# The bias of the output product: added by GpSimd in SBUF, or by VectorE on the way out of PSUM

## The edit

The four copies out of PSUM leave ScalarE's list, and the four bias additions leave GpSimd's. In their place VectorE's list has four additions that read the product in PSUM and the bias in SBUF and write `y_sb`; they stand on the beats of the product (5, 5, 6, 6), ahead of that beat's statistics and row maxima. A PSUM bank is now left when VectorE's addition is done. The stage of the last sequence does the same work as before.

```diff
 # scalar_program
-            def take_y(b, j):
-                e.wait_ge(wo_done, 4 * b + j + 1)
-                e.activation(y_sb[:, 2 * j:2 * j + 2, :],
-                             bank_of(y_taken, 4 * b + j + 1).rearrange("p (u e) -> p u e", u=2),
-                             ACT.Copy).then_inc(y_taken, 1)
...
-                            if j == WO[i]:
-                                take_y(b, i)
 # vector_program
+            def take_y(b, i):
+                rows = slice(2 * i, 2 * i + 2)
+                e.wait_ge(wo_done, 4 * b + i + 1)
+                e.tensor_tensor(y_sb[:, rows, :], bank_of(y_taken, 4 * b + i + 1).rearrange("p (u e) -> p u e", u=2),
+                                bo[:, :].unsqueeze(1).to_broadcast([P, 2, E]), ALU.add).then_inc(y_taken, 1)
+
             def stats_y(b, i):
-                e.wait_ge(y_done, 4 * b + i + 1)
+                e.wait_ge(y_taken, 4 * b + i + 1)
                 row_stats(1, lambda t: y_sb[:, t, :], 2 * i, 2 * i + 2)
...
                         for i in range(4):
+                            if j == WO[i]:
+                                take_y(b, i)
+                        for i in range(4):
                             if j == STATS1[i]:
                                 stats_y(b, i)
 # gpsimd_program
-            def add_bias(b, j):
-                rows = slice(2 * j, 2 * j + 2)
-                e.wait_ge(y_taken, 4 * b + j + 1)
-                e.tensor_tensor(y_sb[:, rows, :], y_sb[:, rows, :], bo[:, :].unsqueeze(1).to_broadcast([P, 2, E]),
-                                ALU.add).then_inc(y_done, 1)
...
-                        for i in range(4):
-                            if j == WO[i]:
-                                add_bias(b, i)
```

More of the change, by code:

```diff
@@ L198, in attention_ffn_program @@
         const_pool, pool_step, max_cut = sem("const_pool"), sem("pool_step"), sem("max_cut")
-        rest_done, low_done, y_done, added1 = sem("rest_done"), sem("low_done"), sem("y_done"), sem("added1")
+        rest_done, low_done, added1 = sem("rest_done"), sem("low_done"), sem("added1")
         shift_ready, last_added = sem("shift_ready"), sem("last_added")
```

## The computation

```python
def attention(x, Wq, Wk, Wv, Wo, bo):            # x: (16, 1024, 256), 16 heads of 8
    left = x[..., :128]
    q, k, v = ((left @ W.T).reshape(N, S, 16, 8) for W in (Wq, Wk, Wv))
    att = softmax(einsum('nqhd,nkhd->nqkh', q, k) / 4, axis=2)
    return einsum('nqkh,nkhd->nqhd', att, v).reshape(N, S, 128) @ Wo.T + bo

def coupling_ffn(x, ...):
    gf = global_net(x.mean(axis=1))              # three small layers
    out = x
    for _ in range(3):
        tf = coupling_net(out)                   # 256 -> 256 -> 128 -> 64 -> 1, gelu between, sigmoid last
        coupling = 0.1 + adaptive_range * (0.7 * gf + 0.3 * tf - 0.5) * 2.0
        out = out + coupling * twist(out)        # quarters swapped and negated
    return out

x = x + layernorm(attention(layernorm(x), ...))
x = x + layernorm(coupling_ffn(layernorm(x), ...))
```

## Where the time went without the edit

| | before |
|---|---|
| median of three runs | 3401.14 us |
| the profiled execution, its own time | 3397.87 us |
| its span | 3396.1 us |
| granted TensorE clock, mean share of full | 0.985 |
| TensorE busy | 3225.2 us (95%) |
| VectorE busy | 2962.9 us (87%) |
| ScalarE busy | 2873.4 us (85%) |
| GpSimd busy | 974.5 us (29%) |
| chain that ended last | PE 61%, DVE 18%, ACT 9%, issue 4%, POOL 4% |

### Its profile

One profiled execution on the slowest core, in us unless ns is written; L12 is line 12 of the kernel. 1 busy time (PEld: TensorE's weight loads), 2 busy tenths in 40 slices (PEclk: granted clock), 3 DMA queues, 4 the chain that ended last, 5 costly groups with the idle time before them and its releaser, 6 DMA issues.

```text
span 3396.1 us, 56586 instructions
## 1 busy us (share of the span) xinstructions
PE 3225.2 (95%) x19712; PEld 942.6 (28%) x19712; DVE 2962.9 (87%) x5517; ACT 2873.4 (85%) x3812; POOL 974.5 (29%) x1382
## 2 busy tenths in 40 slices
PE   6989999999999999999999999999999999999987
PEld 2222232322323232232322323232232322323223
DVE  7999989898898988989888898988989888898943
ACT  3868979798897979979798897989979798896975
POOL 5012060421505124060421505124060421504015
PEclk7998999999999999999999999999999999999999
DMA  3111111121111112121121111112121121111001
GB/s 89 26 42 43 32 50 33 43 50 43 50 31 50 43 39 54 32 62 32 45 48 45 50 31 47 46 39 54 32 62 32 45 48 45 38 31 51 8 23 38
DMA packets 97500, 144.76 MB, mean 43 GB/s; under 512 B 49472, under 2 KB 60096, under 8 KB 89408
## 3 DMA queue, kind: packets, MB, share of 16 engines
q1 hardware_dynamic: 93520, 123.83, 13.8%
q0 software_dynamic: 3696, 17.31, 2.8%
HBM read 34.61 MB, written 32.51 MB: 20 GB/s over the span
## 4 chain that ended last, share of the span: by engine, by line
PE 61%; DVE 18%; ACT 9%; issue 4%; POOL 4%; SPq 3%; DMA 1%; DVEq 0%; POOLq 0%; ACTq 0%
PE heads_ps L514 24%; PE ring_ps L481 14%; DVE max_parts L974 12%; PE scoresT_ps L499 11%; PE scoresT_ps L602 5%; ACT p_sb L719 4%; DVE stats L985 3%; POOL y_sb L1257 2%; PE scoresT_ps L607 2%; ACT headsT L728 1%; SPq L346 1%; DVE moments L995 1%; POOL rstd L1243 1%; ACT state L790 1%; SPq L321 1%
## 5 line engine op out<-in xcount | busy, mean ns | idle before, releaser
L974 DVE TENSOR_REDUCE max_parts<-ring_ps 128x1 f32<-128x512 f32 x3744 | 2368.5, 683 | 229.2 <-PE ring_ps L481 169.3
L719 ACT ACTIVATE p_sb<-scoresT_ps 128x1024 f32<-128x1024 f32 x2048 | 1970.4, 1024 | 81.3 <-PE scoresT_ps L499 57.4
L481 PE MATMUL ring_ps<-k_rows,q_rows 48*128 48x512 bf16 x3744 | 1085.9, 384 | 33.0 <-DVE max_parts L974 23.6
L514 PE MATMUL heads_ps<-p_sb,v_sb 128*9 128x512 f32 x8192 | 1071.3, 595 | 18.0 <-ACT headsT L728 11.9
L499 PE MATMUL scoresT_ps<-q_rows,k_rows 51*128 51x512 bf16 x4096 | 1021.0, 383 | 7.1 <-ACT p_sb L719 4.3
L481 PEld LDWEIGHTS ring_ps<-k_rows,q_rows 48*128 48x128 bf16 x3744 | 265.4, 94 | 1352.0 <-DVE max_parts L974 1240.7
L1235 POOL CAST max_wide<-max_all 128x16 bf16<-128x16 f32 x128 | 25.1, 196 | 1744.5 <-DVE max_all L980 1744.5
L602 PE MATMUL scoresT_ps<-state,w 128*128 128x512 f32 x732 | 365.9, 623 | 13.0 <-DVE state L1038 12.1
L830 ACT ACTIVATE p_sb<-scoresT_ps,b 128x512 f32<-128x512 f32 x180 | 123.7, 687 | 195.5 <-PE scoresT_ps L602 194.6
L499 PEld LDWEIGHTS scoresT_ps<-q_rows,k_rows 51*128 51x128 bf16 x4096 | 206.7, 93 | 224.5 <-ACT p_sb L719 211.4
L514 PEld LDWEIGHTS heads_ps<-p_sb,v_sb 128*9 128x9 f32 x8192 | 124.3, 88 | 288.5 <-issue 278.1
(11 more groups left out here) (198 smaller groups left out, 2705.0 us busy)
## 6 DMA issues: line engine op xcount, KB each, us to landing
q_rows<-parts SPq DMA_DIRECT2D x744, 32.0 KB
k_rows<-parts SPq DMA_DIRECT2D x744, 32.0 KB
x_sb<-in_x SPq DMA_DIRECT2D x16, 1024.0 KB, 4.9
x_in<-in_x SPq DMA_DIRECT2D x15, 1024.0 KB, 5.4
out<-x_sb SPq DMA_DIRECT2D x15, 1024.0 KB, 3.9
out<-x_in POOLq DMA_DIRECT2D x15, 1024.0 KB, 7.9
q_rows<-max_rows SPq DMA_DIRECT2D x512, 3.0 KB
feat_h<-headsT SPq DMA_DIRECT2D x512, 16.0 KB
```

Source lines behind the costliest of these rows:

```text
L481: e.matmul(ring_bank(max_taken, u + 1), q_rows[rows, slot, pair, h * BANK + qb * P:h * BANK + (qb + 1) * P], k_rows[rows, slot, pair, kh * ...
L514: m = e.matmul(heads_ps[32 * j:32 * j + DH + 1, :], v_sb[:, b % 2, kb, 4 * (group % NG) + j, 0:DH + 1], p_sb[:, n % 2, j, :], start=(kb == ...
L719: e.activation(p_sb[:, n % 2, 2 * two:2 * two + 2, :].rearrange("p h n -> p (h n)"), scoresT_ps[:, (2 - 2 * two) * BANK:(4 - 2 * two) * BA ...
L974: e.tensor_reduce(max_parts[:, gi % 2, kh, col:col + 1], bank_of(max_taken, u + 1), AX.X, ALU.max).then_inc(max_taken, 1)
```

## A guess before measuring

VectorE's exit from beat 7 was taken to bound each stage: 3.3 to 3.5 us replace 3.14 us, 0.2 to 0.4 us later, 3 to 6 us over 15 stages; less small gains, +3 us gives 3404 us, range 3393 to 3411.

## On the chip

About level: a run takes 0.16% less time than it did.

The changed kernel takes 3398.99 us (median of 20 runs, 3393.39 to 3400.64), the kernel before 3402.11 us beside it (20 runs, 3396.95 to 3410.35). The ratio is 0.9984, with a 95% interval of 0.9977 to 0.9991: faster by 0.16%, where 3404 us and slightly slower had been forecast.

What follows compares the result with a forecast made beforehand.

Steps and rivals of the forecast that it cites:

- two sums of over 3 us: VectorE, beats 5 to 7 of each coupling stage: 3.3 to 3.5 us added against 3.14 us of idle time removed.
- Where the time is decided: Beats 5 to 7 of each coupling stage: what counts is when VectorE, busy 13.97 of 14.00 us, leaves beat 7.
- What was added: VectorE, beats 5 to 7: four additions, 2.71 us, plus new waits for output products, 0.6 to 0.8 us.
- What was removed: VectorE, beats 5 to 7: 3.14 us of idle time per stage goes with ScalarE's copies and GpSimd's additions.
- the freer GpSimd: GpSimd's state update can move forward; with PSUM banks released earlier, this gives a little back.
- Where the idle time came from: VectorE's waits per stage: 0.93 + 0.48 + 0.50 us for GpSimd's additions, 1.23 us ahead of a row maximum.
- The other side as it was put: Copies and additions were the chain, VectorE's additions fit its idle time, earlier banks spare TensorE 0.7 us per stage: 3391 us.
- PSUM banks are left earlier: TensorE, each stage: gives a little back; on the opposing case, spares some 0.7 us.

## Afterwards

### Why the prediction was wrong

The forecast was 3404 us, slightly slower; measured were 3398.99 us against 3402.11 us, ratio 0.9984 (0.9977 to 0.9991). The number lay in the range, the direction was wrong. That it came so close is partly luck, as two sums of over 3 us were set against each other and the smaller one lacked two terms.

**Where the time is decided: right.** The prediction said that the stage's length hangs on when VectorE comes out of beats 5 to 7. In six kernels that time, from the first output product of a stage to VectorE's row moments at the end of beat 7, lay between 8.27 and 11.51 us, and the common stage between 202.14 and 205.20 us, in step with it.

**What was added: right.** Four additions and new waits for the output product were put at 3.3 to 3.5 us. From start to start the four additions took 2.61 us of VectorE's time. The waits were 0.17 + 0.53 + 0.17 = 0.87 us, where two of 0.35 us had been worked out and 0.6 to 0.8 us estimated. That makes 3.48 us in all.

**What was removed: a term was missing, and this is the step that failed.** The prediction set what was added against 3.14 us of VectorE's idle time alone, and assumed that VectorE's other instructions take as long after the change as before. The main cause of the measured outcome is that one of them does not: a multiplication of the coupling net, both inputs of which VectorE reads from SBUF, took 1.11 us while GpSimd's bias addition ran, and takes 0.68 us without it, 0.43 us less. A smaller term was missing as well: the row statistics, no longer in pairs behind waits, take 0.22 us less. So 3.14 + 0.43 + 0.22 = 3.79 us went and 3.48 us came, and to 0.01 us that is what was measured: VectorE's way from its last division to the moments got 0.30 us shorter (9.67 to 9.37 us) instead of 0.2 to 0.4 us longer. The common stage fell from 203.74 to 203.48 us, 3.1 us over the twelve stages in the middle.

Two runs show that the multiplication decides the sign. With additions of the old size put back on GpSimd, their result unused, it took 1.23 us, 0.12 us more than before the change, and the common stage 204.06 us, 0.32 us more: what is left beside the 0.12 us is a longer stage, as forecast; the kernel took 3418.11 us, ratio 1.0027 to the kernel before. With GpSimd memsets in their place, which read nothing and only write, it took 0.69 us, the stage 203.41 us and the kernel 3397.76 us, ratio 0.9971. The same run shows that the freer GpSimd, which the prediction counted as a small gain, gave none: GpSimd was as full as before there.

The Trainium skill has this rule in "SBUF — State Buffer", section "Who interferes with whom": "A DVE instruction with two SBUF inputs contends with a GpSimd instruction that reads SBUF", and not with one that only writes it. By that rule, the traces agree: 1.11 and 1.23 us beside additions that read, 0.69 us beside memsets. Either engine can be the one that loses: in one stage of the kernel with the unused additions the multiplication took 0.69 us and GpSimd's pair of additions 2.98 us instead of 2.62 us. The same section says that an instruction of VectorE with at most one SBUF input, outside the 2-port perf modes, does not contend. The traces agree here too: VectorE's bias addition, which has one input in PSUM, took 0.69 us in the changed kernel also while GpSimd ran a multiplication of two SBUF tiles, and the row maxima kept their 0.68 us beside GpSimd's additions.

**Where the idle time came from: partly wrong.** The 3.14 us were put down to ScalarE's copies and GpSimd's additions. 1.23 us of them were a wait for TensorE, which stays at 1.25 us when the additions are left out. The change gains there because it fills the wait with additions.

**The other side as it was put: partly right.** It was said that the gain could come if GpSimd's additions and ScalarE's copies were themselves the chain. They were on it: with GpSimd's additions left out and nothing in their place the common stage took 202.14 us and the kernel 3378.24 us, ratio 0.9912. But VectorE's additions did not fit wholly into its idle time; they gave back 1.34 us of the 1.60 us per stage. What it is worth that PSUM banks are left earlier was not tried by itself and stays open.

**What neither side saw.** In the kernel before, a late GpSimd made ScalarE's copies late and VectorE with them: its way to the moments took 10.73 us instead of 10.11 us in three of twelve stages of one trace. After the change it took 9.84 to 9.86 us in all twelve stages, in two traces.

**Both halves were needed.** With ScalarE's copy kept and only the addition moved to VectorE, the kernel took 3441.10 us, ratio 1.0094 to the kernel before, since VectorE waited 1.50 + 1.27 us for the copies.

### What to carry to other kernels

When work moves from one engine to another, compare not only idle times but also the lengths of the instructions that ran beside it: a two-input VectorE instruction in SBUF that takes longer than its equals (here 1.11 us against 0.68 us) can point to a GpSimd neighbour that is worth taking away. An addition that VectorE makes while it reads PSUM can pay even when VectorE is 87% busy, if it replaces a way over two other engines on which that engine waits; here 0.87 us of waits took the place of 3.14 us. Keeping the hop over ScalarE lost the gain. And fewer hops make the stages more even, as a late neighbour is no longer passed on.

### What the runs showed beyond that

A small delay was not only itself. With GpSimd's unused additions TensorE's wait behind VectorE's maxima grew to 1.53 to 1.55 us in most stages, from 1.00 us; in six of twelve stages the granted clock then fell to its lower level, and in one of them four products took 3.68 us instead of 1.98 us. So 0.58 us more per stage became 19 us over the twelve stages (2462.32 against 2443.16 us), where 0.58 us alone make 7 us. Why the clock fell in some stages and not in others behind waits of the same length stays open; in the kernel before waits of 1.89 us passed without it. Two executions of the kernel before also differed by 8.4 us, with nearly the same middle (2447.71 and 2448.10 us) and another clock at the two ends: granted clocks of 0.79 and 0.63 between 240 and 310 us.
